# Layer 0 of a four-layer graph network: mask bounds on VectorE, side work spread over the chunks

## What was changed

Ten units instead of six are capped, in seven chunks; both units of chunks 1, 3 and 14 are. VectorE makes one bound for each such chunk, and GpSimd none. The conversions of masks and edges, the bounds and three parts of the weight preparations get places of their own in the chunks. The values are copied out of PSUM by ScalarE without their bias: softmax rows sum to one, so bv goes through Wo once and is added to bo. The first half's norm steps move within chunks 12 to 15.

```diff
-CAPPED = range(7, 28, 4)
+CAPPED = (2, 3, 6, 7, 10, 17, 22, 24, 28, 29)
+CAPPED_CHUNKS = sorted({u // 2 for u in CAPPED})
 O0_AT = 24
-PREPARE_AT = 3
-MASK_AHEAD = 3
-EDGES_AT = 4
+AFTER_SCALE, BETWEEN_CLIPS = 0, 1
+MASKS_AT = {(0, AFTER_SCALE): (1,), (0, BETWEEN_CLIPS): (2,), (1, AFTER_SCALE): (3,), (2, AFTER_SCALE): (4,),
+            (2, BETWEEN_CLIPS): (5, 6), (5, AFTER_SCALE): (7,)}
+EDGES_AT = {(4, AFTER_SCALE): (0,), (6, AFTER_SCALE): (1, 3), (7, AFTER_SCALE): (2,), (8, AFTER_SCALE): (4,),
+            (9, AFTER_SCALE): (7,), (10, BETWEEN_CLIPS): (6,), (11, AFTER_SCALE): (5,)}
+CAPS_AT = {(1, AFTER_SCALE): (1, 3), (4, AFTER_SCALE): (5,), (7, AFTER_SCALE): (8,), (10, AFTER_SCALE): (11,),
+           (11, AFTER_SCALE): (12,), (13, BETWEEN_CLIPS): (14,)}
+PRODUCTS_AT, REDUCTIONS_AT, BETA_AT, COPIES_AT, BETA_END_AT = 5, 7, 8, 10, 13
...
# GpSimd
-            def upper_bound(u):
...
-                pool.tensor_scalar(cap(u), maskB[:, c, half * HALF:(half + 1) * HALF], E_HI, E_LO, ALU.add,
-                                   ALU.max).then_inc(S["cap_ready"], 1)
...
+                    pool.wait_ge(S["bv_read"], 1)
+                    pool.tensor_tensor(rows[:, BO0, :], rows[:, BO0, :], through_wo[:], ALU.add)
...
# TensorE
+                mm(slot[0][:, 0:P], cols[:, 4:5].broadcast_to((P, P)), wT[:, WO, :],
+                   start=True, stop=True).then_inc(S["bv_psum"], 1)
...
# ScalarE
+            def values0():
+                act.wait_ge(S["v_psum"], 1)
+                go(vn[:], acc[:].rearrange("p i c -> p (i c)"), ACT.Copy).then_inc(S["v_ready"], 1)
...
                     weights(2 * n + 1)
+                    if n == 0:
+                        values0()
...
# VectorE
+                def upper_bound(m):
+                    if m < T:
+                        v.wait_ge(S["mask0_ready"], m + 1)
+                    v.tensor_scalar(cap(2 * m), maskB[:, m % T, m // T * HALF:(m // T + 1) * HALF], E_HI, E_LO, ALU.add,
+                                    ALU.max).then_inc(S["cap_ready"], 1)
...
                 for n in range(CHUNKS0):
+                    if n == PRODUCTS_AT:
+                        weights_times_vectors()
+                    if n == REDUCTIONS_AT:
+                        reduce_weights()
                     if n >= 2:
                         scale(n - 2)
                     if n == O0_AT // 2:
                         residual(0)
-                    if n == 0:
-                        for c in range(1, MASK_AHEAD):
-                            layer0_mask(c)
-                    if n == PREPARE_AT:
-                        prepare_weights()
-                        softplus_start()
-                    clip(2 * n)
-                    if n + MASK_AHEAD < T:
-                        layer0_mask(n + MASK_AHEAD)
-                    if EDGES_AT <= n < EDGES_AT + T:
-                        edges_as_floats(n - EDGES_AT)
-                    clip(2 * n + 1)
-                    if n == 0:
-                        values0()
-                    if n == PREPARE_AT + 2:
-                        softplus_end()
-
-                    if n == O0_AT // 2:
                         norm_stats(0, tA)
                     if n == O0_AT // 2 + 1:
                         centre(0, tA)
-                    if n == O0_AT // 2 + 2:
+                    if n == O0_AT // 2 + 3:
                         scale_and_add(0)
-                    if n == EDGES_AT + T:
+                    prepared(n, AFTER_SCALE)
+                    if n == BETA_AT:
+                        softplus_start()
+                    if n == COPIES_AT:
+                        copy_weights()
+                    clip(2 * n)
+                    prepared(n, BETWEEN_CLIPS)
+                    clip(2 * n + 1)
+                    if n == BETA_END_AT:
+                        softplus_end()
+                    if n == O0_AT // 2:
                         v.wait_ge(S["edge_relu"], T)
...
# before the loop
+            v.wait_ge(S["bv_psum"], 1)
+            v.tensor_scalar(through_wo[:], slot[0][:, 0:P], float(T), None, ALU.mult).then_inc(S["bv_read"], 1)
             queries0(0)
```

More of the change, by code:

```diff
@@ L43 @@
 CHUNKS0 = NH * T
-CAPPED = range(7, 28, 4)
+CAPPED = (2, 3, 6, 7, 10, 17, 22, 24, 28, 29)
+CAPPED_CHUNKS = sorted({u // 2 for u in CAPPED})
 O0_AT = 24
-PREPARE_AT = 3
-MASK_AHEAD = 3
-EDGES_AT = 4
+AFTER_SCALE, BETWEEN_CLIPS = 0, 1
[3 more added lines that the diff above has]
+            (9, AFTER_SCALE): (7,), (10, BETWEEN_CLIPS): (6,), (11, AFTER_SCALE): (5,)}
+EDGE_ORDER = [c for at in sorted(EDGES_AT) for c in EDGES_AT[at]]
+CAPS_AT = {(1, AFTER_SCALE): (1, 3), (4, AFTER_SCALE): (5,), (7, AFTER_SCALE): (8,), (10, AFTER_SCALE): (11,),
+           (11, AFTER_SCALE): (12,), (13, BETWEEN_CLIPS): (14,)}
+PRODUCTS_AT, REDUCTIONS_AT, BETA_AT, COPIES_AT, BETA_END_AT = 5, 7, 8, 10, 13
 EDGES_EARLY = 3
@@ L97 @@
             "L2_gnn_wo", "L3_gnn_W_out"]
-COLS = ["L0_gnn_bq", "L0_gnn_bk", "L2_gnn_bq", "L2_gnn_bk"]
-ROWS = ["L0_gnn_bv", "L0_gnn_bo", "L0_gnn_gamma", "L0_gnn_beta", "L2_gnn_bv", "L2_gnn_bo",
+COLS = ["L0_gnn_bq", "L0_gnn_bk", "L2_gnn_bq", "L2_gnn_bk", "L0_gnn_bv"]
+ROWS = ["L0_gnn_bo", "L0_gnn_gamma", "L0_gnn_beta", "L2_gnn_bv", "L2_gnn_bo",
         "L1_gnn_a", "L3_gnn_a_src", "L3_gnn_a_dst"]
 SQUARE = len(MATRICES)
-BV0, BO0, GAMMA, BETA, BV2, BO2, A1, _, A3_SRC, A3_DST = range(10)
+BO0, GAMMA, BETA, BV2, BO2, A1, _, A3_SRC, A3_DST = range(9)
 SIGNALS = (
     "x_in0 x_in1 weights0_in weights_in rows_in x_stored "
-    "consts h_relu biased early_ready "
+    "consts h_relu biased early_ready bv_psum bv_read "
     "mask0_ready edge_relu amax_t cap_ready mask1_ready "
@@ L195, in build @@
         rows = sb("rows", [P, A3_DST + 1, P])
+        through_wo = sb("through_wo", [P, P])
         wa1 = sb("wa1", [P, 2])
@@ L277, in cap @@
         def cap(u):
-            return pair[:, 0, CAPPED.index(u) % 2 * HALF:(CAPPED.index(u) % 2 + 1) * HALF]
+            at = CAPPED_CHUNKS.index(u // 2) % 2
+            return pair[:, 0, at * HALF:(at + 1) * HALF]
         def stack_at(i, h, of_q):
@@ L446, in biases @@
                                    ALU.add).then_inc(S["biased"], 1)
-            def upper_bound(u):
[L451 to L455, removed]
-                pool.tensor_scalar(cap(u), maskB[:, c, half * HALF:(half + 1) * HALF], E_HI, E_LO, ALU.add,
-                                   ALU.max).then_inc(S["cap_ready"], 1)
             for m in range(CHUNKS0):
-                for u in (2 * m + 4, 2 * m + 5):
-                    if u in CAPPED:
-                        upper_bound(u)
                 if m == 1:
@@ L657, in scores @@
                     dst = [slot[slot0(2 * n + h // 2)][:, h % 2 * HALF:(h % 2 + 1) * HALF] for h in range(H0)]
+                    if n == 0:
+                        pe.wait_ge(S["bv_read"], 1)
                     for h in range(H0):
+                        u = 2 * n + h // 2
                         hs = slice(h * DH0, (h + 1) * DH0)
                         last = mm(dst[h], k0T[hs, c * P:(c + 1) * P], q0T[hs, cols_q],
-                                  start=True, stop=2 * n + h // 2 in CAPPED)
-                    if half == 0:
+                                  start=True, stop=u in CAPPED)
+                        if h % 2 and u in CAPPED and (u % 2 == 0 or u - 1 in CAPPED):
+                            last.then_inc(S["s0_ready"], 1)
+                    if half == 0 and not (2 * n in CAPPED and 2 * n + 1 in CAPPED):
                         pe.wait_ge(S["mask0_ready"], c + 1)
@@ L668, in scores @@
                             last = mm(dst[u % 2 * 2 + i], identB[:], maskB[:, c, cols_q], start=False, stop=True)
-                        last.then_inc(S["s0_ready"], 2 if u + 1 in CAPPED else 1)
+                        last.then_inc(S["s0_ready"], 2 if u % 2 == 0 and u + 1 in CAPPED else 1)
                 def values(m):
@@ L1082, in layer0 @@
                     weights(2 * n)
-                    if n == PREPARE_AT + 1:
+                    if n == BETA_AT + 2:
                         softplus()
                     weights(2 * n + 1)
+                    if n == 0:
+                        values0()
                 inverse_sums(CHUNKS0 - 2)
@@ L1091, in edge_masks @@
                 for c in chunks:
-                    act.wait_ge(S["edge_relu"], c + 1)
+                    act.wait_ge(S["edge_relu"], EDGE_ORDER.index(c) + 1)
                     go(mask1[:, c, :], edge[:, c, :], ACT.Sign).then_inc(S["mask1_ready"], 1)
@@ L1312, in norm_apply @@
                 return last
[L1314 to L1319, removed]
             def values2(i):
@@ L1360, in edges_as_floats, with weights_times_vectors @@
                                 accum_out=largest[:, c:c + 1]).then_inc(S["edge_relu"], 1)
-            def prepare_weights():
+            def weights_times_vectors():
                 v.wait_ge(S["weights_in"], n_weights)
+                v.wait_ge(S["rows_in"], 16)
```

(13 more changed lines are left out.)

## The computation

```python
h = relu(layernorm(x))
q, k, v = h @ Wq.T + bq, h @ Wk.T + bk, h @ Wv.T + bv        # 4 heads of 32
scores = clip(q @ k.T / sqrt(32), -10, 10)
scores = where(adj == 0, -10, scores)
ctx = softmax(scores) @ v
out = ctx @ Wo.T + bo + h
x = x + layernorm(out) * gamma + beta
```

## Where the time went without the edit

| what | value |
|---|---|
| median of 3 runs | 288.36 us |
| profiled execution, slowest core | span 286.3 us |
| TensorE / VectorE / ScalarE / GpSimd busy over the span | 88% / 83% / 72% / 65% |
| 15 to 30 us: TensorE / VectorE busy, granted clock | 13.02 / 9.67 of 15 us, 0.89 |
| 30 to 45 us: the same | 12.78 / 13.66 of 15 us, 0.89 |
| 45 to 60 us: the same | 14.34 / 12.79 of 15 us, 1.00 |
| 60 to 75 us: the same | 14.19 / 14.18 of 15 us, 1.00 |
| 75 to 90 us: the same | 14.48 / 13.86 of 15 us, 1.00 |
| VectorE's weight preparations, from first to last | 30.69 to 34.30 us |
| VectorE: scale ahead of chunk 4 begins; last clip ends | 36.80 us; 85.85 us |
| GpSimd's bounds | 6, mean 2.50 us |

### One profiled run, no edit

The page is one execution under the profiler, slowest core; times in us unless marked ns, Lnnn a source line. Parts: engine busy times, 40 slices in busy tenths (PEclk is TensorE's granted clock), DMA queues, the critical chain, the costliest instruction groups (busy, mean ns, idle before and its releaser), DMA issues.

```text
span 286.3 us, 5289 instructions; the slowest of 8 cores (282.5 to 286.3 us)
## 1 busy us (share of the span) xinstructions
PE 253.0 (88%) x2011; PEld 136.7 (48%) x2011; DVE 237.5 (83%) x437; ACT 206.8 (72%) x294; POOL 186.1 (65%) x138
## 2 busy tenths in 40 slices
PE   3979889999997989879999999999997398789885
PEld 3542222223224678846767777777764122122224
DVE  3475989888998798687997999999858999999953
ACT  1354847887776798955899899887644999789921
POOL 7127175797746610139999999999620689977950
PEclk9997979999999999999999999999999669697999
DMA  4999000000000020002440000000000000000001
GB/s 120 209 326 322 25 0 2 1 0 2 0 3 1 0 76 0 2 0 78 143 149 1 2 2 2 0 2 2 3 1 0 0 2 0 0 2 0 0 2 73
DMA packets 3912, 11.15 MB, mean 39 GB/s; under 512 B 688, under 2 KB 944, under 8 KB 3888
## 3 DMA queue, kind: packets, MB, share of 16 engines
q1 hardware_dynamic: 3600, 10.16, 11.5%
q10 hardware_dynamic: 288, 0.66, 1.1%
HBM read 10.29 MB, written 0.52 MB: 38 GB/s over the span
## 4 chain that ended last, share of the span: by engine, by line
PE 46%; DVE 11%; ACT 6%; issue 2%; POOL 0%; DVEq 0%; ACTq 0%; POOLq 0%
PE psum L551 11%; PE acc L975 8%; PE acc L824 6%; PE psum L802 6%; DVE ring L1756 3%; PE psum L787 3%; PE acc L968 2%; DVE tiles L1756 1%; ACT edge L1104 1%; ACT edge L1098 1%; PE psum L929 1%; PE acc L847 1%; DVE ring L1605 1%; DVE hT L1756 1%; ACT tiles L1226 1%
## 5 line engine op out<-in xcount | busy, mean ns | idle before, releaser
L537 POOL TENSOR_TENSOR tiles<-tiles,edge 128x1024 f32<-128x1024 f32 x20 | 46.9, 2379 | 16.9 <-ACT tiles L1227 16.9
L1068 ACT ACTIVATE ring<-psum 128x1024 f32<-128x1024 f32 x32 | 31.1, 1021 | 18.6 <-PE psum L668 18.6
L1605 DVE CUSTOM_DVE_ANT_0 ring<-psum,maskB 128x1024 f32<-128x1024 f32 x32 | 39.0, 1217 | 0.0
L1153 ACT ACTIVATE ring<-ring,small 128x1024 f32<-128x1024 f32 x32 | 36.6, 1145 | 0.2 <-DVE small L1605 0.2
L478 POOL TENSOR_TENSOR xs<-xs,tC 128x512 f32<-128x512 f32 x13 | 20.8, 1599 | 22.4 <-DVE tC L1412 22.4
L975 PE MATMUL acc<-tiles,v 128*32 128x512 f32 x128 | 33.5, 671 | 1.2 <-POOL tiles L537 1.2
L551 PE MATMUL psum<-ident,ring 128*128 128x128 f32 x256 | 33.6, 274 | 0.0
L551 PEld LDWEIGHTS psum<-ident,ring 128*128 128x128 f32 x256 | 29.4, 140 | 5.5 <-issue 1.9
L1756 DVE SCALAR_TENSOR_TENSOR ring<-psum,vn,edge 128x1024 f32<-128x1024 f32 x24 | 29.1, 1278 | 1.6 <-issue 0.6
L498 POOL TENSOR_SCALAR maskB<-v 128x1024 bf16<-128x1024 int32 x8 | 28.9, 3637 | 2.0 <-DVE hn L1310 1.2
L1402 DVE TENSOR_SCALAR ring<-ring 128x1024 f32<-128x1024 f32 x26 | 21.8, 844 | 7.2 <-ACT ring L1068 6.8
(11 more groups left out here) (289 smaller groups left out, 676.8 us busy)
## 6 DMA issues: line engine op xcount, KB each, us to landing
edge<-in_adjT SPq DMA_DIRECT2D x8, 512.0 KB, 13.5
v<-in_adj SPq DMA_DIRECT2D x8, 512.0 KB, 3.3
rows<-in_rows ACTq DMA_DIRECT2D x1, 640.0 KB, 9.5
xin<-in_x SPq DMA_DIRECT2D x2, 256.0 KB, 3.4
out<-xs SPq DMA_DIRECT2D x2, 256.0 KB, 2.1
wT<-in_matrices SPq DMA_DIRECT2D x1, 320.0 KB, 15.1
wT<-in_matrices SPq DMA_DIRECT2D x1, 256.0 KB, 5.5
w<-in_L_gnn_W SPq DMA_DIRECT2D x2, 64.0 KB, 14.6
```

What stands on the lines that cost most here:

```text
L537: pool.tensor_tensor(tile, tile, edge[:, n % T, :], ALU.mult).then_inc(S["p3_pool"], 1)
L1068: go(ring[:, u % RING, :], slot[slot0(u)], ACT.Exp, scale=SCALE).then_inc(S["e0_done"], 1)
L1153: go(ring[:, w % RING, :], ring[:, w % RING, :], ACT.Exp, scale=-1.0, bias=nm2[:, w:w + 1], accum_out=z2[:, w:w + 1]).then_inc(S["p2_ready ...
L1605: v.tensor_tensor_reduce(out=ring[:, w % RING, :], in0=slot[1 - w % 2], in1=maskB[:, w // H0, :], scale=-SCALE, scalar=-FLOOR, op0=ALU.add ...
```

## A guess before measuring

VectorE was to replace TensorE as the limit in most late chunks of layer 0; 6.5 us gained by chunk 4 less 2.5 given back made 4 us, hence 284.2 us, range 281.0 to 287.5.

## On the chip

The edit saved 1.2% of the run time.

The changed kernel takes 285.44 us (median of 4 runs) against 288.67 us for the kernel before (also a median of 4 runs, one more than in the table above): a ratio of 0.9884, 95% interval 0.9841 to 0.9926, or 3.3 us. One run in four that a lower clock on one die had lengthened is left out of the ratio. The profiled execution has a span of 283.6 us on its slowest core (286.3 before); the cores range from 280.4 to 283.6 us.

The account below looks back on a forecast made before the run.

Parts of the forecast that it names:

- 2.5 us given back: Layer 0's loop from chunk 4 on: the stretch of 49 us was to become about 51.5 us.
- "part" of 2 us of stretched clips: Late chunks: VectorE lost about 2 us to stretched clips, part of which was to end with GpSimd's six bounds.
- 2.0 us of new bounds: From chunk 4 on: five half-tile bounds, about 0.4 us each, were to be added to VectorE's work.
- The named waits: First five chunks: TensorE's waits for VectorE, 1.98 and 2.22 us, with slow matmuls after each; both causes were to go.
- one conversion of 0.6 us: From chunk 4 on: a mask of about 0.6 us was to be subtracted from VectorE's added work.
- Chunk 4's start "at about 30 instead of 36.8 us": Layer 0's loop: chunk 4's clips were to start at about 30 us instead of 36.8, 6 to 7 us earlier.
- VectorE as the new limit in the late chunks: Most late chunks of layer 0: VectorE was to replace TensorE as the limit, the 49 us stretch becoming about 51.5.
- 5.5 us more work: VectorE from chunk 4 on: preparations 3.6, five bounds 2.0, net capped clip 0.5, less a mask of about 0.6 us.
- 3.9 us of idle time: VectorE from chunk 4 on: it idled 3.9 us there before the change.
- The feared gaps in the late chunks: VectorE's uneven late chunks open three gaps with slow matmuls, costing 6 us: kernel at 290 us; slower given 0.09.
- the whole gain reaches the end: Behind layer 0's loop: the net 4 us was all on the path, since later stages start from the loop's end.

## Looking back

### Why the prediction was right, and which terms were mis-sized

**The direction held, and the size held in part by luck.** The forecast was 284.2 us, 4.2 us faster; the kernel came to 285.44 against 288.67 us, 3.3 us faster. The main cause is that VectorE hardly stands any more in layer 0's loop: from its second mask conversion to its last clip it idled 6.5 us on the median core and 9.45 us on the slowest before, and 0.8 and 0.75 us after. It uses that time for the bounds and for the work that used to hold up the first four chunks, whose end, the scaling ahead of chunk 4, came at 33.74 us on the median core and 36.80 us on the latest, and now comes at 30.80 and 31.93 us. With the values' copy, the preparations and the mask conversions put back together to their places of before, VectorE idled 3.8 us on the median core and 5.7 us on the slowest, that scaling started at 35.29 us on the median core, and the kernel came to 1.28% over the kernel before. The luck lies in errors that cancel: the forecast took a start of chunk 4 6.5 us earlier, less 2.5 us given back behind it. On the two slowest cores it was 5.6 us (36.80 against 31.25 us), less 0.9 us, and another 1.7 us, which the sum did not have, was lost behind the loop.

**The bounds had to leave GpSimd for the gain to appear.** With the seven bounds made by GpSimd again and all else as in the changed kernel, the kernel took 288.71 us, 0.24% over the kernel before (interval -0.12 to 0.59%). The forecast put this term at "part" of 2 us of stretched clips, set against 2.0 us of new bounds. It measured otherwise: with the bounds on GpSimd, VectorE saves 3.9 us of them and loses 4.7 us to longer instructions. A clip of 0.69 us takes 1.64 to 1.75 us beside an addition of GpSimd, and ends 0.55 us after that addition does. The Trainium skill, page "SBUF — State Buffer", section "Who interferes with whom", says that GpSimd and some VectorE instructions, of which `tensor_scalar` can be one, take turns on a shared pair of ports, and that the later one waits for the whole of the other. These two clips agree with that. The time lost by VectorE covers only what was lost in the loop, 1.3 us on the latest core; why the stages behind it also got longer is open.

**The named waits were where the prediction saw them, but not what they cost.** It read TensorE's waits of 1.98 us (for the values) and 2.22 us (behind the preparations), each with slow matmuls behind it, as two causes removed. The first was that of the slowest core, the only one with slow matmuls behind it; others waited from nothing to 1.69 us, and in the changed kernel a wait of 0 to 1.82 us for the second clip stands in its place. The second stood on every core, and four of the eight then had a granted clock of 0.89 from 30 to 46 us. It did not cost them time: from the scaling ahead of chunk 4 to the last clip they took 49.04 to 49.07 us, and the four at 1.00 took 49.21 to 49.23 us. With the preparations alone put back the second wait returned, at 2.71 us on core 0, with slow matmuls, and the kernel took 285.66 us, 0.3 us more than the change. The values' copy alone cost 1.0 us, the masks' old places alone 0.9 (neither clear of zero), and all three 7.0. One late part is made up for, as VectorE does other work meanwhile; with all three, TensorE is so late that VectorE stands too, for 5.7 us of the loop instead of 0.75 on the slowest core, whose granted clock was 0.82 from 18 to 46 us. The prediction gave the new places of the early masks no term, though on the slowest core of the kernel before VectorE stood 1.35 us for the adjacency block of the second mask that it converts ahead of its first clip. It only took one conversion of 0.6 us out of the late chunks, and that one stays there: mask 7 was converted in chunk 4 and is now in chunk 5.

**Chunk 4's start "at about 30 instead of 36.8 us" was taken from one core.** 36.8 us was the one core whose clock fell in chunks 0 and 1 (0.86 from 18 to 30 us); the median core had 33.74. So the typical gain there was 2.9 us and not 6 to 7, and 1.9 us of that is the preparations' move behind this mark. The kernel's time is that of the slowest core, though, so an outlier counts: in 44 timed executions of the kernel before the median core's span was 284.1 to 284.4 us (medians on the chips used) with the slowest core 1.6 to 2.7 us above it, and in three of the changed kernel 282.5 us with the slowest 1.1 us above it.

**VectorE as the new limit in the late chunks: right, and over-priced.** Four plain clips done twice, about 2.6 us of work, made the kernel 4.2 us slower (part of that by falls of TensorE's clock), and going back to six capped units, 2.1 us more matmuls, did not make it slower (ratio 0.9866). But the stretch of 49 us became 49.95 us, not 51.5. The forecast's own terms, 5.5 us more work against 3.9 us of idle time, give about 50.6 us; for the other 0.9 us it names no term. On the slowest cores VectorE was busy 4.5 us longer there, and the idle time had been 4.2 us. Terms inside were off as well: the preparations take 2.6 us where they lie now instead of 3.6 (in chunk 3 one multiplication of 0.28 us had taken 1.40 us beside an addition of GpSimd), a bound takes 566 ns instead of 400, and a capped clip 1528 ns on average instead of 1220, as some meet GpSimd; plain clips got shorter, 790 ns from 844.

**The feared gaps in the late chunks did not slow TensorE, but they are near.** The rival forecast was that VectorE's uneven late chunks make TensorE wait and then run slowly, at 2 us each time. Chunk 5 was to open such gaps; its waits are 0.47 and 0.31 us, the longest late one is 1.41 us, and the granted clock is 1.00 up to 86 us. With the four clips done twice, TensorE waited 2.63 us in chunk 9 and its clock fell on seven of eight cores between 40 and 70 us. These cores took 0.7 to 1.0 us longer from chunk 4 to the last clip than the eighth, not 2.

**That the whole gain reaches the end, since the stages behind start from the loop's end, failed in part.** Behind the loop, the granted clock fell on 5 cores of 8 (2 before), and a reduction of VectorE waits 1.7 us longer on such a core. On the profiled slowest cores 4.6 us at the last clip became 2.95 us. What tips a core into it was not tried: the waits ahead of it, 1.24 and 0.78 us, are the same in both kernels, and a wait of 0.89 us for the last clip is new.

### What to carry to other kernels

Look at all cores before sizing a wait: the slowest core's trace overstates what a typical core gains (6 to 7 us forecast, 2.9 us on the median core), and the time from a common mark to the end shows whether a change acts before or behind that mark. A wait of a busy engine is worth little if the engine that it waits for does work then that has to be done anyway; double a cheap instruction, as with the four clips, to see who sets the pace, and check that the clock did not fall with it. Work moved from GpSimd to a nearly full VectorE can pay, when GpSimd's instructions lengthen VectorE's by more than that work (4.7 us against 3.9 us here).

### What the runs showed of the hardware that was not expected

The same wait is followed by slow matmuls on some cores only. With the values' copy and the preparations put back, TensorE waited 2.71 us for the same clip on cores 5 and 1:

```profile
34.12 1.79 PE L687 MATMUL acc<-ring,ones 128*32 128x512 f32 x8 [2.71 <-DVE ring L1423]
35.66 1.96 PE L687 MATMUL acc<-ring,vn 128*32 128x512 f32 x8
```

```profile
33.93 1.06 PE L687 MATMUL acc<-ring,ones 128*32 128x512 f32 x8 [2.71 <-DVE ring L1423]
34.81 1.04 PE L687 MATMUL acc<-ring,vn 128*32 128x512 f32 x8
```

About 1.9 us against 1.04 is the step between the clock's two levels, 1.2 and 2.4 GHz. The Trainium skill, page "TensorE: Matmul & The Clock Gate", Part 1, says of the rise to the higher level at a kernel's start that its point varies, because the monitor of the engine's activity runs on by itself and does not start with the kernel. The two cores would fit that for a fall as well, but no run here shows why one fell and the other did not. What a fall costs depends on the place. In the kernel before, the one in chunk 3 cost nothing that the stretch from chunk 4 on shows (49.04 to 49.07 us with it, 49.21 to 49.23 without). With the preparations alone put back, the stretch from chunk 4 on was 47.45 to 47.48 us on the cores at 1.00 and 48.41 to 48.45 on the five at 0.83 (30 to 40 us), 1.0 us. With the masks at their old places, the fall in chunks 0 and 1, with the wait of 2.1 us or more ahead of it, went with a start of chunk 4 about 3 us later.
